# Cross attention scores: from two stacked 128-row products to three 64-row products on the two row halves of the array

## The edit

A score tile becomes three products of 64 rows in place of two of 128. The two tiles of a step are computed in turn, product by product: the first on rows 0 to 63, the second on rows 64 to 127, each into its own PSUM bank. `q_stack` now has, on the first half of the rows, the even query tiles of a head, high and low, and on the second half the odd ones; the DMA that fills it reads and writes pieces of 128 values (512 bytes) where it had rows of 512 values. `k_stack` is as it was. Both tiles of a step now wait for both exponents of the step before. The low-by-low term is no longer computed.

```diff
-            k_stack, q_stack = sb("x_k_stack", [P, 2, 2, 2, N], F32R), sb("x_q_stack", [P, 2, 2, N], F32R)
+            k_stack, q_stack = sb("x_k_stack", [P, 2, 2, 2, N], F32R), sb("x_q_stack", [P, 2, 2, 2, N // 2], F32R)
@@ move_queries(m)
                     for a in range(2):
                         for half in range(2):
-                            sp.dma_start(q_stack[H2[half], m % 2, a, :].bitcast(F32),
-                                         q_made[H2[a], half, :].bitcast(F32)).then_inc(q_moved[m % 2], 16)
+                            sp.dma_start(
+                                q_stack[H2[half], m % 2, a, :, :].rearrange("p w (u n) -> p w u n", n=P).bitcast(F32),
+                                q_made[H2[a], :, :].rearrange("p w (u two n) -> p w u two n", two=2, n=P)[
+                                    :, :, :, half].bitcast(F32)).then_inc(q_moved[m % 2], 16)
@@ TensorE
-                def score(n):
-                    m, h, t = n // 8, n // NT, n % NT
-                    if n % 8 == 0:
+                def scores(j):
+                    m, h, u = j // 4, j // 2, j % 2
+                    if j % 4 == 0:
                         pe.wait_ge(k_moved[m % 2], 64 * (m // 2 + 1))
                         pe.wait_ge(q_moved[m % 2], 64 * (m // 2 + 1))
-                    if n >= 2:
-                        pe.wait_ge(exp_done, n - 1)
-                    for part in (LOW, HIGH):
-                        last = pe.matmul(score_ps[n % 2][:, :], q_stack[:, m % 2, h % 2, t * P:(t + 1) * P],
-                                         k_stack[:, m % 2, h % 2, part, :], start=(part == LOW), stop=(part == HIGH))
-                    last.then_inc(scored, 1)
+                    if j:
+                        pe.wait_ge(exp_done, 2 * j)
+                    for n, (q, k) in enumerate(PRODUCTS):
+                        for half in range(2):
+                            last = pe.matmul(score_ps[half][:, :], q_stack[H2[half], m % 2, h % 2, q, u * P:(u + 1) * P],
+                                             k_stack[H2[half], m % 2, h % 2, k, :], start=(n == 0), stop=(n == 2))
+                            if n == 2:
+                                last.then_inc(scored, 1)
@@ the order of a step
                 for j in range(FIRST, END):
-                    for n in tiles_at(j):
-                        score(n)
+                    if tiles_at(j):
+                        scores(j)
```

## What the kernel has to compute

```python
q_r = jnp.einsum('bshq,hqr->bhsr', q_big, W_qr)        # r = 64
k_r = jnp.einsum('bld,hdr->bhlr', kv_rope, W_kr)
scores = jnp.einsum('bhsr,bhlr->bhsl', q_r, k_r)       # 512 x 512 for each graph and head
attn = jax.nn.softmax(scores, axis=-1)
ctx_c = jnp.einsum('bhsl,bld->bhsd', attn, kv_rope)
ctx_lat = jnp.einsum('bhsd,hkd->bshk', ctx_c, w_kc_kv)
out = ctx_lat.reshape(b, s, H * K) @ Wo.T
```

## Where the time went without the edit

| what | us |
|---|---|
| median time | 2127.91 |
| profiled execution, its own time | 2130.77 |
| profiled execution, span | 2129.0 |
| TensorE busy in the span | 1877.9 (88%) |
| score products (L1251), 512 of 128 x 512, busy | 141.4 |
| TensorE idle before score products, in all | 1.6 |
| weight loads of the score products, one | about 0.19 |
| exponent (L1388), 256 of 128 x 512, busy | 176.3 |
| maximum (L1477), 256 of 128 x 512, busy | 169.8 |

### One profiled run, no edit

How to read it: one execution, slowest core, us unless ns; L and a number is a source line. 1 busy time by engine, 2 the same in 40 slices (tenths; PEclk the granted TensorE clock), 3 DMA queues, 4 the chain that set the end, 5 groups by cost and what they waited for, 6 DMA issues and landing times. The chain is left out here.

```text
span 2129.0 us, 25212 instructions
## 1 busy us (share of the span) xinstructions
PE 1877.9 (88%) x8708; PEld 1349.0 (63%) x8708; DVE 1328.1 (62%) x2717; ACT 988.2 (46%) x2082; POOL 829.7 (39%) x556
## 2 busy tenths in 40 slices
PE   4897868798489489999999999999679999999998
PEld 3443434344264467778888888888347777777776
DVE  6985979578632267777777777777553434333343
ACT  3885868588350255555555555555231211212121
POOL 0355546556200054555565565555112222222222
PEclk7898989899699599999999999999889999999999
DMA  5213121211540545555545554542100000000002
GB/s 187 79 48 89 44 86 52 69 48 46 193 158 6 170 128 159 172 155 165 162 119 164 162 147 136 162 134 89 46 0 30 28 18 30 15 30 16 30 1 79
DMA packets 83053, 194.56 MB, mean 91 GB/s; under 512 B 9456, under 2 KB 35312, under 8 KB 77168
## 3 DMA queue, kind: packets, MB, share of 16 engines
q1 hardware_dynamic: 80128, 183.18, 28.7%
q10 hardware_dynamic: 2800, 9.77, 1.3%
HBM read 115.58 MB, written 27.00 MB: 67 GB/s over the span
## 5 line engine op out<-in xcount | busy, mean ns | idle before, releaser
L1238 POOL TENSOR_SCALAR x_expo<-x_expo,x_rsums 128x512 f32<-128x512 f32 x256 | 400.0, 1570 | 347.7 <-DVE x_rsums L1482 346.9
L1388 ACT ACTIVATE x_expo<-x_score_ps,x_neg_max 128x512 f32<-128x512 f32 x256 | 176.3, 689 | 208.4 <-DVE x_neg_max L1477 208.3
L1691 POOL TENSOR_TENSOR f_z_low<-f_z,f_z_high 128x512 fp32r<-128x512 f32 x64 | 83.2, 1300 | 455.9 <-ACT f_z_high L1818 455.9
L363 PEld LDWEIGHTS g_turn_ps<-ident,g_expo 128*128 128x128 f32 x1024 | 118.4, 148 | 222.9 <-DVE g_probs_t L567 188.5
L363 PE MATMUL g_turn_ps<-ident,g_expo 128*128 128x128 f32 x1024 | 170.2, 293 | 97.5 <-DVE g_probs_t L567 95.3
L1893 DVE SCALAR_TENSOR_TENSOR f_z<-f_up_ps,f_scale_now,f_silu 128x512 f32<-128x512 f32 x64 | 48.0, 750 | 303.6 <-PE f_up_ps L1742 295.2
L620 DVE CUSTOM_DVE_ANT_0 g_expo<-g_relu_ps,g_mask 128x512 f32<-128x512 f32 x256 | 174.0, 680 | 75.9 <-ACT g_relu_ps L452 75.7
L1528 DVE TENSOR_TENSOR x_probs_low<-x_turn_ps,x_probs_high 128x512 fp32r<-128x512 f32 x256 | 176.5, 689 | 62.8 <-ACT x_probs_high L1421 62.1
L458 ACT ACTIVATE g_expo<-g_expo,g_neg_max 128x512 f32<-128x512 f32 x256 | 182.7, 713 | 48.4 <-DVE g_neg_max L620 47.9
L452 ACT ACTIVATE g_relu_ps<-g_neigh,g_self_cols 128x512 f32<-128x512 f32 x256 | 172.5, 674 | 54.7 <-DMA g_neigh<-score_rows 41.8
L1325 PE MATMUL x_out_ps<-x_o_now,x_latent_high 128*128 128x512 f32 x512 | 191.6, 415 | 4.3 <-DVE x_res L1542 2.3
(11 more groups left out here) (212 smaller groups left out, 4138.3 us busy)
## 6 DMA issues: line engine op xcount, KB each, us to landing
x_k_stack<-x_k_made SPq DMA_DIRECT2D x128, 256.0 KB, 4.7
x_o_now<-o_split SPq DMA_DIRECT2D x24, 1024.0 KB, 4.8
g_neigh<-score_rows SPq DMA_DIRECT2D x64, 256.0 KB, 3.3
x_q_stack<-x_q_made SPq DMA_DIRECT2D x128, 128.0 KB, 2.4
x_w_now<-w_split SPq DMA_DIRECT2D x24, 640.0 KB, 4.2
o_split<-x_o_now SPq DMA_DIRECT2D x8, 1024.0 KB, 7.9
f_raw<-in_up_gate SPq DMA_DIRECT2D x16, 512.0 KB, 3.6
w_split<-x_w_now SPq DMA_DIRECT2D x8, 640.0 KB, 4.3
```

Of the source, the lines that this page charges most:

```text
L363: last = pe.transpose(turn_ps[i % 2][:, c * P:(c + 1) * P], expo[:, i % NE, c * P:(c + 1) * P], ident[:, :])
L1238: pool.tensor_scalar(expo[:, n % NE, :], expo[:, n % NE, :], rsums[:, n % 8:n % 8 + 1], None, ALU.mult).then_inc(probs_ready, 1)
L1388: act.activation(expo[:, n % NE, :], score_ps[n % 2][:, :], ACT.Exp, bias=neg_max[:, n % 8:n % 8 + 1], accum_out=sums[:, n % 8:n % 8 + 1]) ...
```

## Expected

TensorE was taken to bound the cross attention. Score products per step would take 0.69 + 0.15 = 0.84 us, 0.08 us less, saving 10 us over 128 steps: 2117 us, from 2098 to 2160.

## Timing with the edit

The kernel now needs 0.92% more time.

The kernel after the change takes 2147.5 us against 2127.8 us before: 1.0092 times as long, 95% interval 1.0069 to 1.0115. It is slower by about 20 us, 0.9%. In the profiled execution the score products begin at 739 us and end at 1495 us of the span, where they had run from 742 to 1480: this stretch grew by 18 us, from 738 to 756 us.

The account below looks back on a forecast made before the run.

Parts of the forecast that it names:

- TensorE sets the time in this stage: Middle of the cross attention: TensorE busy 199.08 of 200 us, so a product taken off it there shortens the kernel.
- The halves work at the same time: Score products: two 64-row halves overlap, so six products fill three slots, 0.69 us, not six slots, 1.38 us.
- The prediction's strongest case for slower: Row halves overlap in neither products nor loads: 0.46 us more per step, 59 us, 2187 us; slower overall had chance 0.28.
- 0.15 us is lost around the group of paired products, so they take 0.84 us instead of 0.92: Score group of each step: 0.69 + 0.15 = 0.84 us, 0.08 us less per step, 10 us over 128 steps.
- Six weight loads fit: Score group: six loads instead of four, at most 0.13 us each, take up to 0.77 us, not past 0.84.
- The smaller query moves and the wait for both exponents cost nothing: Score inputs: 512-byte query pieces, issued three steps ahead, were given nothing; the wait for both exponents costs little.

## Afterwards

### Why the prediction was wrong

The forecast was 2117 us, 10 us faster; the kernel became 20 us slower (2147.5 us after 2127.8 us). The main cause: the array is taken into a form of two 64-row halves and back once in each of 128 steps, and that round trip costs 0.39 us, while the three paired slots in place of four full ones save only 0.23 us. The net 0.16 us x 128 = 20 us is what was measured. That the time lies in the stated range of 2098 to 2160 us is luck: its upper part was kept for halves that do not overlap, and they overlap. Against a kernel in which three full 128-row products per step filled the same three slots without any change of form, the changed kernel spends 0.39 us more per step from the last product ahead of the scores to the second one behind them (1.549 us against 1.159), and is 41 us longer as a whole.

Where the 0.39 us lie, by the trace: the first score product starts 0.32 us after the last product of the other form, where products of one form follow each other at 0.235 us (0.08 lost); the second pair starts 0.34 us after the first (0.11 lost); the first product of the full form comes another 0.09 us late behind the last pair; and the one behind it 0.11 us late. That is the same loss twice, once on the way in and once on the way out. The 0.08 to 0.09 us are a pause at the change of form for which the profile shows no wait. The 0.11 us we read as a weight load that is not hidden: behind a full product of the same form the load starts a slot ahead of its product (1244.56 for 1244.80 before the change), across the change of form it starts with it (both at 1253.44 after). The kernel before shows the same without any change of form: behind the short transposes the load of an output product starts only 0.03 us ahead (1247.18 for 1247.21), and the next product follows 0.32 us later (1247.53), not 0.23. The split into these two parts is read from the starts; no run took one of them away alone, and why no load is brought forward across the change stays open.

The Trainium skill, "TensorEngine Tiling (Array Packing)", section Key Properties, states that changing the tiling mode, as against the tile, drains TensorE. The trace agrees with it as far as it shows a pause of 0.08 to 0.09 us at each change; the 0.11 us for the load come on top.

Point by point:

- *TensorE sets the time in this stage.* Right in the main: it is busy for 198.9 of 200 us in the middle after the change too, and 128 times the 0.16 us that a step lost are the 20 us by which the kernel grew. But counting all 128 steps alike was too much: with three full 128-row products per step, one slot less without a change of form, the kernel gained 21 us and not 30. The first 32 steps gave 3.0 us of it where 7.4 were to be had, as TensorE waits there for operands from VectorE and for the exponent.
- *The halves work at the same time.* Right, and wholly: one more pair of half products per step cost 0.24 us between the starts and 0.25 us by the time, the price of one full product. The prediction's strongest case for slower, halves that work one after the other and 2187 us, did not happen; the time went to that side for another reason.
- *0.15 us is lost around the group of paired products, so they take 0.84 us instead of 0.92.* This step failed: the cost of the change of form was sized at 0.15 us and measured 0.39 us. The 0.15 us came from four half-width products (column halves, of plain float32) in the graph attention, from the first one's start to the start of what follows them. That distance holds only the inner half of the loss. Measured here the group takes 0.89 us, that is 0.20 us and not 0.15 over three slots, and two more parts lie outside it: 0.08 us ahead of the first score product and 0.11 us behind the first query product. These 0.05 + 0.08 + 0.11 = 0.24 us turn the 0.08 us of gain per step into 0.16 us of loss.
- *Six weight loads fit.* Right for the loads within the group: the six lie within 0.53 us, less than the three slots. But the first load of each form is not hidden behind a product, which the prediction did not count.
- *The smaller query moves and the wait for both exponents cost nothing.* Right: with both kept but the scores made of four full 128-row products, the kernel took 1.0011 times its time before (1.0000 to 1.0023).

The signs were in the trace of before. Its weight loads at the group of half-width products in the graph attention (start, length, instructions, idle time ahead of them):

```profile
105.62 0.44 PEld L363 LDWEIGHTS g_turn_ps<-ident,g_expo 128*128 128x128 f32 x4 [0.59 <-DVE g_probs_t L567]
106.23 0.20 PEld L376 LDWEIGHTS g_out_ps<-g_probs_t,g_feat 128*64 128x64 f32 x4 [0.17 <-issue]
107.24 1.41 PEld L354 LDWEIGHTS g_side_ps<-g_wqr,g_kcq_t 128*128 128x128 f32 x12 [0.81 <-issue]
...
111.00 0.47 PEld L386 LDWEIGHTS g_side_ps<-ident,g_rsum_wide 128*128 128x128 f32 x4
```

At 106.23 and at 107.24 the loads of a new form start with their own products, after an idle time for which the profile shows no wait ("issue"); at 111.00, without a change of form, they start 0.1 us ahead of the product at 111.10. And four transposes that lead into the half-width form last 0.53 us (105.70 to 106.23), where four that lead into more of their own last 0.44 us (111.10 to 111.54):

```profile
111.10 0.60 PE L386 MATMUL g_side_ps<-ident,g_rsum_wide 128*128 128x128 f32 x4
111.54 0.60 PE L363 MATMUL g_turn_ps<-ident,g_expo 128*128 128x128 f32 x4
```

That is the 0.09 us ahead of the group, which the prediction left out.

### What to carry to other kernels

Whether packing two half-size products into the array pays is decided per visit, not per product. A visit to the 64-row form, in and out, cost 0.39 us here, and a slot of 512 columns is 0.23 us. So, by these numbers, a group has to save at least two slots before it is worth entering. Set the saving against what stands there now, not against half products one after the other: two stacked products per tile already used all rows, and the new form saved one slot of four. When a cost is read from a group of instructions of another form, measure from the last product ahead of it to the second one behind it, and compare the start of each weight load with the start of its product.

### What the runs showed of the hardware that was not expected

- A change of the array's form between 128x128 and 64x128 cost about the same on the way in and on the way out, 0.19 to 0.20 us each, and weight loads were not brought forward across it (the weight loader idle for 0.36 us ahead of each).
- Two 64-row halves with 512 columns each overlap wholly: inside a visit the pairs follow each other at 0.23 us, one slot of a full product, with three pairs and with four, and six weight loads lie within 0.53 us.
- With the scores split into two visits per step the kernel took about 72 us more than with one, of which some 40 are the second visit itself. About 29 us, by estimate, came through VectorE, as output products had to wait for the low part of the latents (19 us) and query products for their PSUM bank (10 us).
